# Two of eight row chunks fetched by TensorE instead of one, with its one-hots made two groups early and the first pass's comparisons read from PSUM

## The diff under test

`FETCH` goes from 1 to 2: GpSimd gathers six chunks of a group and TensorE fetches two, with 30 matmuls in place of 15, twice as many one-hots and two picks. `low_onehots` leaves `pick_rows` for a function of its own, which is called two groups ahead, where it was called one ahead. In the first pass the positions that the three destination comparisons read are copied once to PSUM (`ps_pos`) and read from there.

```diff
-FETCH = 1
+FETCH = 2
...
-        def make_onehots(S, i, k):
+        def make_onehots(S, i, k, pos):
...
-        def pick_rows(dve, LR, OT, HI, ids, BR, ps_G, G, i, k):
+        def make_low_onehots(dve, LR, OT, HI, ids, i, k):
 
             i, k = i + k // K, k % K
-            n = K * i + k
             v = nc.vector
             dve.wait_ge(low_loaded[k].sem, low_loaded[k].at(16 * i + 16))
             v.tensor_tensor(OT[0:BN, k, :, :, :], LR[0:BN, k, :].rearrange("p (g e) -> p g e", e=P).unsqueeze(2).to_broadcast([BN, FETCH, FIVE, P]),
...
                             ALU.is_equal).then_inc(high_made.sem, 1)
+
+        def pick_rows(dve, HI, BR, ps_G, G, i, k):
+
+            i, k = i + k // K, k % K
+            n = K * i + k
+            v = nc.vector
             chunks_free(dve, i, k)
             dve.wait_ge(high_made.sem, high_made.at(n + 1))
             for g in range(FETCH):
...
                 ids = pb("ps_ids", [P, BANK], F32, es)
+                ps_pos = ids[:, FIVE:FIVE + P]
...
+                        v.tensor_copy(ps_pos, pos[:, :])
                         make_ids(ids)
                         split_table(HP, rest[:, :, :, :])
-                        pick_rows(dve, LR, OT, HI, ids, BR, ps_G, G, 0, 0)
+                        for k in range(2):
+                            make_low_onehots(dve, LR, OT, HI, ids, 0, k)
+                        pick_rows(dve, HI, BR, ps_G, G, 0, 0)
...
-                                                        pos[:, 0:w].unsqueeze(1).to_broadcast([P, HALF, w]),
+                                                        ps_pos[:, 0:w].unsqueeze(1).to_broadcast([P, HALF, w]),
                                                         field[:, bass.ds(i * U + HALF * k, HALF)].unsqueeze(2).to_broadcast([P, HALF, w]), ALU.is_equal)
-                                    make_onehots(S, i, k).then_inc(onehot_made.sem, 1)
+                                    make_onehots(S, i, k, ps_pos).then_inc(onehot_made.sem, 1)
+                                if not (last_turn and k >= K - 2):
+                                    make_low_onehots(dve, LR, OT, HI, ids, i, k + 2)
                                 if not (last_turn and k == K - 1):
-                                    pick_rows(dve, LR, OT, HI, ids, BR, ps_G, G, i, k + 1)
+                                    pick_rows(dve, HI, BR, ps_G, G, i, k + 1)
```

More of the change, by code:

```diff
@@ L1675, in _ @@
                                 if not with_self:
-                                    make_onehots(S, i, h).then_inc(onehot_made.sem, 1)
+                                    make_onehots(S, i, h, pos).then_inc(onehot_made.sem, 1)
                                 dve.wait_ge(arrived[h].sem, arrived[h].at(16 * i + 16))
```

## The computation

```python
# first network, two layers: rows of h by source, times a weight, summed by destination
deg = segment_sum(ones, dst);  inv_deg = 1 / max(deg, 1) where deg > 0
msg = h[src] * edge_weight[:, None]
h_neigh = segment_sum(msg, dst) * inv_deg
h = h @ W_self[l].T + h_neigh @ W_neigh[l].T + b_neigh[l]     # relu after l == 0
# second network, two layers: rows of h by source, times a coefficient for each edge and feature
h = h * norm_out
m = h[src] * (a_mu + exp(a_ls) * eps)
agg = segment_sum(m, dst)
h = agg * norm_in @ W + b                                     # relu between, softmax at the end
# third and fourth network: attention over the same edges; not touched by the change
```

## The kernel as it stood

| | |
|---|---|
| time, median of three | 11116.37 us |
| the profiled execution's own time | 11107.19 us |
| its span in the trace | 11105.4 us |
| mean granted TensorE clock | 0.64 of full speed |
| TensorE busy | 6177.3 us (56%) |
| VectorE busy | 5870.4 us (53%) |
| ScalarE busy | 1852.9 us (17%) |
| GpSimd busy | 5983.1 us (54%) |
| DMA | 1689.91 MB, mean 152 GB/s |

### One profiled run, no edit

The page is one execution under the profiler, slowest core; times in us unless marked ns, Lnnn a source line. Parts: engine busy times, 40 slices in busy tenths (PEclk is TensorE's granted clock), DMA queues, the critical chain, the costliest instruction groups (busy, mean ns, idle before and its releaser), DMA issues. The chain is left out here.

```text
span 11105.4 us, 148127 instructions
## 1 busy us (share of the span) xinstructions
PE 6177.3 (56%) x32887; PEld 4533.4 (41%) x32888; DVE 5870.4 (53%) x8499; ACT 1852.9 (17%) x6814; POOL 5983.1 (54%) x6263
## 2 busy tenths in 40 slices
PE   2777666666666665555276555527743333733327
PEld 1556555454444442222165222216622223622227
DVE  6444322244444447888798788888921113611127
ACT  0222344300000001000165100006600000000000
POOL 2777677677767744777100377720017773067760
PEclk8666777767767765676555567755555556855558
DMA  2333444444444435898298488838813333333333
GB/s 60 86 87 87 100 121 121 98 123 122 123 103 123 123 79 176 290 293 292 72 385 313 138 292 292 291 103 353 344 56 82 82 82 74 92 86 81 82 73 107
DMA packets 849238, 1689.91 MB, mean 152 GB/s; under 512 B 393491, under 2 KB 463140, under 8 KB 795255
## 3 DMA queue, kind: packets, MB, share of 16 engines
q1 hardware_dynamic: 443488, 1089.62, 28.0%
q0 software_dynamic: 227424, 434.31, 17.6%
q10 hardware_dynamic: 178256, 165.14, 4.7%
HBM read 1244.70 MB, written 445.40 MB: 152 GB/s over the span
## 5 line engine op out<-in xcount | busy, mean ns | idle before, releaser
L553 POOL DMA_INDIRECT gathered_rows<-node_table,index x2912 | 2824.1, 970 | 1173.1 <-issue 870.9
L573 PE MATMUL ps_sum<-messages,onehots 128*125 128x65 f32 (+3 forms) x13312 | 2206.8, 338 | 787.1 <-ACT messages L811 487.3
L553 POOL DMA_INDIRECT gathered_rows<-rel_table,index x1664 | 1570.5, 944 | 1908.1 <-ACT index L543 1401.7
L573 PEld LDWEIGHTS ps_sum<-messages,onehots 128*125 128x125 f32 x13312 | 2134.6, 253 | 907.4 <-issue 887.8
L553 POOL DMA_INDIRECT gathered_rows<-xl_table,index x1664 | 1573.8, 946 | 1660.1 <-PEq L1440 1153.8
L704 PE MATMUL ps_G<-table_parts,low_onehots 125*128 125x320 bf16 x6240 | 1489.1, 420 | 627.0 <-DVE low_onehots L715 612.0
L1454 PE MATMUL ps_Z<-xr_parts,onehots_turned 125*128 x4992 | 1217.2, 415 | 939.6 <-DVE z L1485 891.2
L1571 PE MATMUL ps_Q<-query_parts,onehots_turned 125*128 x4992 | 655.6, 206 | 1479.0 <-DMA onehots_turned<-onehots_turned 1473.1
L725 DVE TENSOR_TENSOR rows_by_feature<-ps_G,fifth_onehots 128x320 f32<-128x320 f32 x416 | 204.3, 491 | 2063.2 <-PE ps_G L704 2046.3
L704 PEld LDWEIGHTS ps_G<-table_parts,low_onehots 125*128 125x128 bf16 x6240 | 808.4, 134 | 1181.5 <-issue 614.3
L1454 PEld LDWEIGHTS ps_Z<-xr_parts,onehots_turned 125*128 125x128 bf16 x4992 | 620.0, 124 | 1537.5 <-issue 1188.6
(11 more groups left out here) (310 smaller groups left out, 5545.0 us busy)
## 6 DMA issues: line engine op xcount, KB each, us to landing
stash_a<-gathered_rows SPq DMA_DIRECT2D x208, 1300.0 KB
kept_rows<-stash_a SPq DMA_DIRECT2D x208, 1300.0 KB
onehots<-onehots_kept SPq DMA_DIRECT2D x520, 500.0 KB
onehots_turned<-onehots_turned SPq DMA_DIRECT2D x416, 250.0 KB
stash_r<-gathered_rows ACTq DMA_DIRECT2D x208, 272.0 KB
kept_rows<-stash_r SPq DMA_DIRECT2D x208, 272.0 KB
onehots_kept<-onehots ACTq DMA_DIRECT2D x104, 500.0 KB
gathered_rows<-node_table,index POOLq DMA_INDIRECT x2912
```

The costliest lines, as they stand in the source:

```text
L553: pool.indirect_dma_start(G[:, HALF * k + q, 0:width], None, table, bass.IndirectOffsetOnAxis(IDX[:, k, q:q + 1], 0)).then_inc(gathered[k] ...
L573: return nc.tensor.matmul(ps_sum[0:BN, bass.ds(at, width)], S[:, j, :], M, start=False, stop=True, skip_group_check=True)
```

## A guess before measuring

The prediction took GpSimd, issuing seven gathers a group, to bound the four passes. Its sum was 11116 - 518 - 35 + 45 = 10608 us, with a range of 10,530 to 10,800 us.

## Measured

The edit saved 5.3% of the run time.

The changed kernel takes 10528.72 us (median of eight runs, 10524.9 to 10532.33) against 11114.98 us in the same measurement (median of eight, 11108.14 to 11125.49): ratio 0.9472, 95% interval 0.9462 to 0.9483, or 586 us less.

The account below looks back on a forecast made before the run.

Parts of the forecast that it names:

- 518 us for this term: Four passes: removing one of seven gathers a group saves 1.246 x 416 = 518 us if GpSimd stays the limit.
- GpSimd is the limit before and after: Four passes: GpSimd's gathers set the pace; the new 7.48 us a group stays above VectorE's 6.1 and 5.5.
- worth 52 us, of which the forecast counted 35: First pass: gathers slower by 0.083 us beside VectorE's comparisons; PSUM reads give back 0.083 x 6 x 104 = 52, counted 35.
- 45 us of the gain go to stretches of TensorE at 1.2 GHz: Passes: TensorE's stretches at 1.2 GHz take back some of the gain, adding 45 us to the forecast time.
- The added fetch fits only if the clock rises to over 0.9 and 0.83: First and third pass: TensorE's 6.8 and 6.2 us of full-clock work need clocks up from 0.67 and 0.70.
- the clock rises because TensorE no longer waits for its one-hots: TensorE in the passes: one-hots two groups early remove its 612 us wait on low_onehots, so it runs with few gaps.
- the lower clock as the way to a slower kernel: Passes: clock falls after short gaps, TensorE becomes the limit; about 12,700 us wholly at 1.2 GHz; slower by over 0.2%: 0.05.
- the time at today's clocks: First and third pass: with today's mean clocks a group takes 10.1 and 8.9 us, the kernel about 11,200 us.

## Review

### Why the prediction was right on the cause and side, and wrong on two terms of the sum

The main cause is one gather less for each of 416 groups on GpSimd, the engine that limits the four passes. With a seventh gather a group put back into an unread tile, and all else as changed, the kernel took 11050.7 us against the changed kernel's 10528.72: 522 us of the 586. The forecast had 518 us for this term. The rest of the gain is 57 us from the first pass's comparisons, which no longer hold up its gathers.

- **GpSimd is the limit before and after, said the forecast.** Right. Passes two to four each fell by 129.8 to 131.4 us, 1.25 to 1.26 us for each of 104 groups, which is the price of one gather with its 0.3 us of issue. In the changed kernel GpSimd waited for TensorE no more than 0.3 us at a time, 11.9 us in all.

- **The first pass's gathers are held up by VectorE's comparisons with both inputs in SBUF, worth 52 us, of which the forecast counted 35.** The mechanism was right and the size too small. The kernel before with the positions alone read from PSUM took 11048.56 us against 11105.32, 57 us less; the changed kernel with them back in SBUF took 10583.34, 55 us more. The mean gather without the conflict is 944 ns, as in the other passes, so all of it comes back and not two thirds. The 52 us were also short by a gather: the forecast priced the removed seventh gather without its 0.083 us of hold-up, so seven gathers gain it and not six, 0.083 x 7 x 104 = 60 us. The Trainium skill, in "SBUF — State Buffer", section "Who interferes with whom", says that a VectorE instruction with two SBUF inputs contends with a GpSimd instruction that reads SBUF, and that one with at most one such input, outside the two-port modes, does not. The traces agree: with both inputs in SBUF the mean gather took 1020 and 1035 ns, with one in PSUM 944. The Trainium skill also reports, in the same section of that page, that a `tensor_tensor` did not stall a DMA of GpSimd, and infers that the making of descriptors needs only the write interface. The gathers here, which are DMAs of GpSimd, were held up beside such comparisons, one to 1.54 us. Which part of a gather is held was not tested. Only those are held that begin during a comparison, which would fit with a gather that reads its index from SBUF at its start.

- **45 us of the gain go to stretches of TensorE at 1.2 GHz.** This term failed. Such stretches are there, since the mean granted clock is 0.95 in the first pass and 0.89 in the third, but they cost nothing: TensorE was busy 707.5 of 785 us in the first pass, so it had 77 us to spare, and GpSimd, up to the buffers' depth ahead, never saw them. The kernel with the seventh gather and two fetched chunks took 11050.7 us, and the same with the seventh chunk gathered for use and one chunk fetched 11050.28 us: the second fetch costs nothing that can be measured at that pace either. Without the 45, and with 57 for 35, the sum of the forecast would have been 11116 - 518 - 57 = 10541 us. The 12 us between this and the measured time are about what the kernel before differed by from one measurement to another, 11105.32 to 11114.98 us. In the two profiled executions, whose spans differ by 580 us, the two terms leave 5 us open.

- **The added fetch fits only if the clock rises to over 0.9 and 0.83 in the first and third pass, and the clock rises because TensorE no longer waits for its one-hots.** It rose to 0.95 and 0.89, and the work fitted. The reason was incomplete. With one fetched chunk the clock was 0.70 and 0.70 with the one-hots one group ahead and 0.75 and 0.67 with them two ahead; with two chunks it was 0.80 and 0.81 with them one ahead and 0.95 and 0.89 with them two ahead. The second fetch raised it more than the lost waits did, and it took both to get to 0.95.

- **What the early one-hots are for.** The early one-hots alone, with one fetched chunk, gave 11050.28 us and no gain over the 11048.56 of the positions alone, so TensorE's 600 us of waiting for them (the forecast said 612, which is all its idle time in that row) were off the path. The second chunk without them gave 11662.3 us, slower than the kernel before (ratio 1.0503), although the clock was 0.80 there, above the 0.67 of before. What the early one-hots take away is mostly a loop: VectorE picks, makes its comparisons and then the one-hots, only then can TensorE fetch, and only then VectorE picks again, 11.26 us a group in the first pass where GpSimd's six gathers take 7.5. An estimate: with its 5.77 us of fetch replaced by the 4.24 us of the changed kernel's median fetch, this loop would still be about 9.7 us. The forecast named the lower clock as the way to a slower kernel (and put the time at today's clocks at about 11,200 us, where its own group times add up to about 11,250); the order of VectorE's work was the nearer danger.

### What to carry to other kernels

Price the limiting engine's instructions first: where it never waits, work moved off it pays back in full (522 us for 416 gathers of 1.25 us), and a low clock on another engine costs nothing until that engine runs out of spare time. Before the moved work is doubled, follow one turn of the loop between the two helping engines: their pieces add up in turn where one makes the other's input just before it needs its result, and making the input one group earlier breaks the loop. A shorter wait on an engine off the path is worth nothing alone, yet the same edit was worth 1134 us once that engine carried more.

### What the runs showed of the hardware that was not expected

A gather's length depends on what VectorE does when it starts. A gather that begins during a comparison with both inputs in SBUF is longer by what that comparison has left, less 0.13 us: 0.72 us of it left gave 0.60 us more, 0.27 us gave 0.14, and in the changed kernel with the positions back in SBUF 182 of the 183 gathers that began so in the first pass followed this. One that had already begun ran its usual 0.94 us, as did one beside a comparison of 1.48 us with one input in PSUM.

The comparison itself takes the same time from either memory, 1191 ns in the kernel before and 1188 in the changed one for 1000 elements in fp32:

```profile
L559 DVE TENSOR_TENSOR onehots<-pos,dloc 128x1000 f32<-128x1000 f32 x95 | 113.2, 1191 | 0.0
```

```profile
L559 DVE TENSOR_TENSOR onehots<-ps_ids,dloc 128x1000 f32<-128x1000 f32 x93 | 110.5, 1188 | 0.0
```

And one instruction on twice the one-hots takes 1476 ns where half of them take 810, so that the second chunk's cost VectorE 0.67 us and not 0.81.
